# One quarter-wise transposed-token buffer, four output buffers and an earlier square pass in a fused attention and feed-forward kernel

**Profiler page.** One profiled execution on the slowest core, in us unless ns is written; L12 is line 12 of the kernel. 1 busy time (PEld: TensorE's weight loads), 2 busy tenths in 40 slices (PEclk: granted clock), 3 DMA queues, 4 the chain that ended last, 5 costly groups with the idle time before them and its releaser, 6 DMA issues.

```text
span 1811.3 us, 28752 instructions; the slowest of 8 cores (1781.7 to 1811.3 us)
## 1 busy us (share of the span) xinstructions
PE 1665.9 (92%) x11488; PEld 1121.1 (62%) x11488; DVE 623.2 (34%) x1106; ACT 624.3 (34%) x733; POOL 153.0 (8%) x285
## 2 busy tenths in 40 slices
PE   2988899999999999998999999998979899889895
PEld 2476754788885444444444444444868778778784
DVE  5444400001010000031543616545444445545545
ACT  3234310000000101022342524435656556656565
POOL 2000000000001000000000101111011111111110
PEclk9999999999999999999999999999988789999998
DMA  9965177535676854960142414869854645665635
GB/s 149 170 104 86 34 129 106 85 63 89 95 111 96 123 77 121 155 112 12 36 99 58 108 39 94 210 168 222 255 153 122 169 130 156 153 174 152 175 105 198
DMA packets 137042, 221.57 MB, mean 122 GB/s; under 512 B 89040, under 2 KB 103248, under 8 KB 124624
## 3 DMA queue, kind: packets, MB, share of 16 engines
q0 software_dynamic: 30688, 145.77, 41.0%
q1 hardware_dynamic: 106224, 73.98, 15.8%
HBM read 229.15 MB, written 75.50 MB: 168 GB/s over the span
## 4 chain that ended last, share of the span: by engine, by line
PE 80%; DMA 6%; DVE 5%; issue 5%; ACT 3%; SPq 1%; POOL 0%; DVEq 0%; ACTq 0%; POOLq 0%
PE ps_g L546 25%; PE ps_g L580 12%; PE ps_m L712 10%; PE ps_f L726 10%; PE ps_p L656 9%; PE ps_p L648 6%; PE ps_s L617 6%; DMA out<-ob 4%; ACT h1T L750 2%; DMA xf<-x_scr 1%; PE ps_t L534 1%; DMA xb<-x 1%; DVE bnst L916 1%; PE ps_a L629 1%; ACT midT L870 1%
## 5 line engine op out<-in xcount | busy, mean ns | idle before, releaser
L546 PE MATMUL ps_g<-h1T,ws 128*128 128x512 bf16 (+1 forms) x2528 | 455.5, 344 | 20.7 <-ACT h1T L750 20.7
L546 PEld LDWEIGHTS ps_g<-h1T,ws 128*128 128x128 bf16 x2528 | 251.7, 100 | 223.0 <-issue 24.5
L712 PE MATMUL ps_m<-h2T,ud_sb 128*128 128x256 bf16 x2048 | 268.2, 289 | 47.9 <-ACT midT L870 46.9
L870 ACT ACTIVATE midT<-ps_m 128x1024 bf16<-128x1024 f32 x256 | 251.9, 1020 | 138.7 <-PE ps_m L712 137.0
L726 PE MATMUL ps_f<-ud_sb,midT 128*128 128x256 bf16 x2048 | 260.8, 284 | 2.4 <-DVE f_raw L1100 2.4
L712 PEld LDWEIGHTS ps_m<-h2T,ud_sb 128*128 128x128 bf16 x2048 | 210.2, 103 | 85.2 <-issue 50.8
L656 PE MATMUL ps_p<-wo_sb,oT 128*128 128x512 bf16 x1024 | 226.3, 381 | 9.4 <-DVE pb L970 8.4
L726 PEld LDWEIGHTS ps_f<-ud_sb,midT 128*128 128x128 bf16 x2048 | 208.8, 102 | 34.5 <-issue 2.6
L580 PE MATMUL ps_g<-wv,h1T 128*128 128x256 bf16 x2048 | 223.7, 273 | 0.0
L580 PEld LDWEIGHTS ps_g<-wv,h1T 128*128 128x128 bf16 x2048 | 200.4, 98 | 23.4
L656 PEld LDWEIGHTS ps_p<-wo_sb,oT 128*128 128x128 bf16 x1024 | 99.5, 98 | 129.5 <-issue 15.0
(11 more groups left out here) (74 smaller groups left out, 958.1 us busy)
## 6 DMA issues: line engine op xcount, KB each, us to landing
out<-ob POOLq DMA_DIRECT2D x56, 512.0 KB, 4.0
xb<-x POOLq DMA_DIRECT2D x32, 512.0 KB, 13.5
u<-x POOLq DMA_DIRECT2D x16, 1024.0 KB, 9.7
x_scr<-u POOLq DMA_DIRECT2D x16, 1024.0 KB, 4.9
xf<-x_scr SPq DMA_DIRECT2D x16, 1024.0 KB, 6.0
ud_sb<-ud_scr SPq DMA_DIRECT2D x16, 1024.0 KB, 13.8
xq<-x_scr POOLq DMA_DIRECT2D x56, 256.0 KB, 5.4
ws<-wq POOLq DMA_DIRECT2D x8, 1024.0 KB, 36.0
```

The lines of the kernel that those rows point to most:

```text
L546: i = tn.matmul(ps_g[n % 4][:, 0:width], ws[w][:, ct, :], h1T[cn][:, ct, lo:lo + width], start=(ct == 0), stop=(ct == CT - 1))
L712: i = tn.matmul(ps_m[h][:, mi, :], up_sb[gi][:, kt, mt, :], h2T[cn % 2][:, 2 * gi + kt, :], start=(kt == 0), stop=(kt == 1))
L870: s.activation(midT[gg % 2][:, 4 * h:4 * h + 4, :], ps_m[h][:], AF.Gelu).then_inc(s_gel.h, 1)
```

**Old kernel.**

| What | Value |
|---|---|
| time before, median of three | 1796.49 us |
| time of the profiled execution | 1812.91 us |
| its span, slowest core | 1811.3 us |
| spans of the eight cores | 1781.7 to 1811.3 us |
| PE busy over the span | 1665.9 us (92%) |
| ScalarE busy | 624.3 us (34%) |
| VectorE busy | 623.2 us (34%) |
| `ps_m` matmuls (up), line 712 | 2048, 268.2 us, idle before them 47.9 us |
| `ps_f` matmuls (down), line 726 | 2048, 260.8 us, idle before them 2.4 us |
| `ob` stores from issue to landing, median | 4.0 us |

**Computes.**

```python
# x: (8, 2048, 4096); every core has one of the 8 sequences
x = x + layernorm(attn(layernorm(x)))   # one head, q, k, v of width 1024, then Wo to 4096
x = x + layernorm(ffn(layernorm(x)))    # 16 blocks of 256 channels, after a permutation

def ffn(x):
    t = x[:, perm].reshape(tokens, 16, 256)
    t = einsum('bhd,hdm->bhm', t, up)      # up:   (16, 256, 1024)
    t = gelu(t, approximate=False)
    t = einsum('bhm,hmd->bhd', t, down)    # down: (16, 1024, 256)
    return t.reshape(tokens, 4096)[:, argsort(perm)]
```

**Change tried.** One buffer `h2T` takes the place of two. It is overwritten by quarters: a quarter of the next chunk's transposes is issued when the four steps that read it are done, and TensorE waits for quarters. `xf` has two buffers in place of one, `ob` four in place of two. The two `h2_norm` of a chunk move from after steps 1 and 8 to after steps 5 and 6. The loads of weights 6 to 13 are no longer split by a transpose, and tile 3 is loaded ahead of them. In attention, `sq_x` goes between the two halves of `sq_a`, and `attn_norm`, `x1_half` and `small_x` move by a column group.

```diff
...
     kT = sb("kT", [128, 8, S], BF16, KT)
     junk = sb("junk", [128, 1024], BF16, M + 4352)
 
-    h2T = [sb("h2T0", [128, CT, 256], BF16, KT),
-           sb("h2T1", [128, CT, 256], BF16, A3)]
-    xf = sb("xf", [128, C], BF16, X5)
+    h2T = sb("h2T", [128, CT, 256], BF16, KT)
+    xf = [sb("xf0", [128, C], BF16, X5), sb("xf1", [128, C], BF16, A3)]
     ud_at = ([KT + 16 * KB, KT + 24 * KB] + [A + i * 8 * KB for i in range(12)]
              + [R + 8 * KB, R + 16 * KB])
     ud_sb = [sb(f"ud_sb{g}", [128, 4096], BF16, ud_at[g]) for g in range(G)]
...
     dn_sb = [ud_sb[g][:, 2048:4096].rearrange("p (m n) -> p m n", m=8) for g in range(G)]
     f_raw = sb("f_raw", [128, 2, C], BF16, A3 + 16 * KB)
     midT = [sb(f"midT{i}", [128, 8, 256], BF16, R + i * 4 * KB) for i in range(2)]
-    ob = [sb(f"ob{i}", [128, 1024], F32, R + (24 + 4 * i) * KB) for i in range(2)]
+    ob = [sb(f"ob{i}", [128, 1024], F32,
+             (R + 24 * KB if i < 2 else A3 + 8 * KB) + 4 * (i % 2) * KB) for i in range(4)]
     obl = [sb(f"obl{i}", [128, 1024], F32, A + i * 4 * KB) for i in range(8)]
     xq = [sb(f"xq{i}", [128, 1024], BF16, M + 256 + i * 2 * KB) for i in range(2)]
     xql = [sb(f"xql{i}", [128, 1024], BF16, A + (32 + i * 2) * KB) for i in range(8)]
...
         s_r3 = sem("rstd3")
         s_n3 = sem("nmr3")
         s_wf = [sem(f"wf{g}") for g in range(G)]
-        s_xf = sem("xf_in")
+        s_xf = [sem(f"xf{i}_in") for i in range(2)]
         s_h2 = sem("h2")
-        s_h2T = sem("h2T_in")
+        s_h2T = [sem(f"h2T_in{b}") for b in range(4)]
         s_up = sem("up_made")
         s_gel = sem("gelu")
         s_dn = sem("dn_made")
...
         s_add = sem("added")
         s_xq = [sem(f"xq{i}_in") for i in range(2)]
         s_xql = [sem(f"xql{i}_in") for i in range(8)]
-        s_os = [sem(f"ob{i}_stored") for i in range(2)]
+        s_os = [sem(f"ob{i}_stored") for i in range(4)]
         s_osl = sem("obl_stored")
 
 
...
                             n = 8 * cn + j
                             g.wait_ge(s_add.h, n + 1)
                             g.dma_start(out=out_h[t * 128:(t + 1) * 128, lo:lo + 1024],
-                                        in_=ob[n % 2][:]).then_inc(s_os[n % 2].h, 16)
+                                        in_=ob[n % 4][:]).then_inc(s_os[n % 4].h, 16)
                             if j + 2 < 8:
                                 load_xq(cn, j + 2)
 
...
 
                 def load_xf(t):
 
-                    if t >= 1:
-                        sy.wait_ge(s_h2T.h, 16 * t)
+                    if t >= 2:
+                        for b in range(4):
+                            sy.wait_ge(s_h2T[b].h, 32 * (t // 2))
                     sy.wait_ge(s_x1s[t % 2].h, 16 * (t // 2 + 1))
-                    sy.dma_start(out=xf[:], in_=x1_hh[t]).then_inc(s_xf.h, 16)
-
-                def h2_transpose(t):
+                    sy.dma_start(out=xf[t % 2][:], in_=x1_hh[t]).then_inc(s_xf[t % 2].h, 16)
+
+                def h2_transpose(t, b):
+
                     sy.wait_ge(s_h2.h, t + 1)
-                    if t >= 4:
-
-                        sy.wait_ge(s_up.h, 32 * (t // 2 - 1))
-                    sy.dma_start_transpose(h2T[t // 2 % 2][:, :, (t % 2) * 128:(t % 2 + 1) * 128],
-                                           xf[:]).then_inc(s_h2T.h, 16)
+                    if t >= 2:
+
+                        sy.wait_ge(s_up.h, 32 * (t // 2 - 1) + 8 * b + 8)
+                    sy.dma_start_transpose(
+                        h2T[:, 8 * b:8 * b + 8, (t % 2) * 128:(t % 2 + 1) * 128],
+                        xf[t % 2][:, b * 1024:(b + 1) * 1024]).then_inc(s_h2T[b].h, 16)
 
                 for t in range(4, T):
                     load_q(t)
...
                 sy.wait_ge(s_ud.h, 16 * 32)
                 load_wf(0)
                 load_wf(1)
-                h2_transpose(0)
+                for b in range(4):
+                    h2_transpose(0, b)
+
+                sy.wait_ge(s_av.h, 32)
                 load_xf(1)
-
-                sy.wait_ge(s_av.h, 32)
                 for gi in range(2, 6):
                     load_wf(gi)
-                h2_transpose(1)
+                for b in range(4):
+                    h2_transpose(1, b)
                 load_xf(2)
+                load_xf(3)
 
                 sy.wait_ge(s_p.h, 128)
-                for gi in range(6, 10):
-                    load_wf(gi)
-                h2_transpose(2)
-                for gi in range(10, 14):
+                for gi in range(6, 14):
                     load_wf(gi)
 
                 sy.wait_ge(s_x1.h, T)
...
                 sy.wait_ge(s_x1s[0].h, 16 * 8)
                 sy.wait_ge(s_sqq.h, 4)
                 load_wf(15)
-                load_xf(3)
-                for t in range(3, T):
-                    h2_transpose(t)
-                    if t + 1 < T:
-                        load_xf(t + 1)
+                for cn in range(1, 8):
+                    if cn >= 2:
+                        load_xf(2 * cn)
+                        load_xf(2 * cn + 1)
+                    for b in range(4):
+                        h2_transpose(2 * cn, b)
+                        h2_transpose(2 * cn + 1, b)
 
                 def piece(cn, j):
                     t = 2 * cn + j % 2
...
                     sy.dma_start(out=out_h[t * 128:(t + 1) * 128, lo:lo + 1024],
                                  in_=obl[j][:]).then_inc(s_osl.h, 16)
                 sy.wait_ge(s_osl.h, 16 * 8)
-                for i in range(2):
-                    sy.wait_ge(s_os[i].h, 16 * 28)
+                for i in range(4):
+                    sy.wait_ge(s_os[i].h, 16 * 14)
 
 
             @blk.tensor
...
                         cn, gi = divmod(gg, 16)
                         if cn == 0:
                             tn.wait_ge(s_wf[gi].h, 16)
-                        if gi == 0:
-                            tn.wait_ge(s_h2T.h, 32 * (cn + 1))
+                        if gi % 4 == 0:
+                            tn.wait_ge(s_h2T[gi // 4].h, 32 * (cn + 1))
                         for h in range(2):
                             if gg >= 1:
                                 tn.wait_ge(s_gel.h, 2 * (gg - 1) + h + 1)
...
                                 mt = 4 * h + mi
                                 for kt in range(2):
                                     i = tn.matmul(ps_m[h][:, mi, :], up_sb[gi][:, kt, mt, :],
-                                                  h2T[cn % 2][:, 2 * gi + kt, :],
+                                                  h2T[:, 2 * gi + kt, :],
                                                   start=(kt == 0), stop=(kt == 1))
                             i.then_inc(s_up.h, 1)
                     if gg >= 1:
...
                                      AF.Identity).then_inc(s_ave.h, 1)
 
 
-                def sq_a(t):
-                    for q in range(4):
+                def sq_a(t, qs):
+                    for q in qs:
                         if 4 * t + q >= 1:
                             s.wait_ge(s_sqa.h, 4 * t + q)
                         s.wait_ge(s_pe.h, 8 * t + 2 * q + 2)
...
                         t = b + tt
                         if cn < 4 and tt < 3:
                             exp(4 * cn + tt + 1)
-                        sq_a(t)
+                        sq_a(t, (0, 1))
                         if 1 <= t < 15:
                             sq_x(t - 1)
+                        sq_a(t, (2, 3))
 
 
                 def gelu(gg, h):
...
                         if n == 0:
                             s.wait_ge(s_x1s[1].h, 16 * 8)
                             s.wait_ge(s_sqq.h, 8)
-                        if n >= 2:
-                            s.wait_ge(s_os[n % 2].h, 16 * (n // 2))
-                        dst = ob[n % 2]
+                        if n >= 4:
+                            s.wait_ge(s_os[n % 4].h, 16 * (n // 4))
+                        dst = ob[n % 4]
                     s.activation(dst[:], f_raw[:, j % 2, lo:lo + 1024], AF.Identity,
                                  bias=cc4[:, t:t + 1], scale=rstd4[:, t:t + 1]).then_inc(s_fin.h, 1)
 
...
                                            op0=ALU.mult, op1=ALU.mult).then_inc(s_n3.h, 1)
 
                 def h2_norm(t):
-                    v.wait_ge(s_xf.h, 16 * (t + 1))
+                    v.wait_ge(s_xf[t % 2].h, 16 * (t // 2 + 1))
                     v.wait_ge(s_n3.h, t + 1)
-                    v.tensor_scalar(out=xf[:], in0=xf[:], scalar1=rstd3[:, t:t + 1],
+                    v.tensor_scalar(out=xf[t % 2][:], in0=xf[t % 2][:], scalar1=rstd3[:, t:t + 1],
                                     scalar2=nmr3[:, t:t + 1], op0=ALU.mult,
                                     op1=ALU.add).then_inc(s_h2.h, 1)
 
...
                             if t >= 1:
                                 if cq == 1:
                                     small_a(t - 1)
-                                if cq == 3:
+                                if cq == 2:
```

(14 more changed lines are left out.)

**Outcome.** New time over old: 0.957, so faster.

The changed kernel takes 1721.66 us (median of four, 1720.13 to 1728.32). Its ratio to the kernel before is 0.957, interval 0.9512 to 0.9627; 1728 us was predicted. The ratios, and the times of the experiments, leave disturbed runs out, so a ratio can differ from one of the medians given.

What follows compares the result with a forecast made beforehand. The prediction took TensorE to bound the feed-forward stage at 56 us a chunk. From 1796 us it subtracted 60 (buffers), 6 (first chunk end) and 2 (attention), giving 1728 us, range 1712 to 1752.

Steps and rivals of the forecast that it cites:

- What bounds the stage: Feed-forward stage: TensorE bounds it, a chunk of 16 steps needing 56 us where the chain shows 64.6 us.
- The cause is the pair of output buffers: Feed-forward chunk ends: ScalarE's third output piece waits for the first store; four buffers return nearly 8.6 us seven times, 60 us.
- The single transposed buffer costs nothing: Feed-forward stage: no cost if quarters land in time, the last rewritten after step 16, wanted about 42 us later.
- The feared case: Feed-forward transposes: each quarter as slow as a whole one, one after another, 18 us waiting seven times, 1854 us; slower 0.03.
- The first chunk end, 6 us for the late transpose: First feed-forward chunk end: of 6.8 us lost over the late transpose, about 6 us comes back through earlier tile loads.
- Attention, 2 us: Attention stage: the reordering there was taken as 2 us of gain.

**Why the prediction was right, and where its reasons were not.**

**The main cause.** In the kernel before, almost every chunk end of the feed-forward stage lost about 8.6 us of 64.6, because two things met: only two output buffers, and the next tile's whole transpose, which ran beside the first two output stores. The first two stores of a chunk took 7.1 to 10.0 us to land, where in the changed kernel, with no transpose beside them, they take 2.9 to 6.5 us. ScalarE waited for it, GELU stood behind ScalarE, and TensorE waited 43 to 52 us in all, by core; after such a wait it ran at half its clock for up to 3.6 us, which cost about 1.8 us more. The changed kernel removes both causes, and the seven chunks behind the first fall from some 453 us to 392.9.

Either part by itself removes most of the loss. Four buffers put into the kernel before (with one load of weights left out to make room) gave a ratio of 0.9754, some 44 us of 1796; in the seven chunks it is some 36 us on cores 0 to 3. All of the change but the buffers gave 0.9712, some 52 us, of which 40 in the seven chunks and the rest ahead of them. Both together gave 0.957, some 77 us, of which 60 in the seven chunks. So the two parts overlap by some 16 us there, since either one removes part of the same wait. (The intervals of the ratios reach 10 to 14 us either way, so the chunks' own times are the better measure of it.) That the traffic matters by itself was shown with the next tile's load and transposes cut down and two buffers kept: 0.9848, some 27 us. With the transposes alone cut down nothing was gained (0.9961), since the reload of 1 MB behind them then ran beside the second store.

**What bounds the stage: right.** The prediction took the stage as TensorE's, 56 us a chunk, and the rest as loss. Afterwards the stage takes 452.7 us, where 128 steps of 3.5 us are 448, and a chunk between the first and the last takes 55.9 us.

**"The cause is the pair of output buffers", 60 us: the size was right, the cause half of it.** The prediction read the whole stall off the chain and gave it to the buffers. The seven chunks did give back 60 us, but put back to two in the changed kernel the buffers cost only 23.7 us, and four in the kernel before bring some 36 us of the 60. The rest came from the next tile's traffic, whose new place the prediction priced at nothing. The kernel before already held the clue: in its last chunk, which prepares no next tile, the third output piece waited 4.46 us, where in the others it waited 8.5 to 10.6 (core 7).

**"The single transposed buffer costs nothing": right, for the reason given.** TensorE never waits for it. Made to wait for the whole buffer at a chunk's start, it waits 29.0 us in seven waits, and the kernel takes 1761.44 us (one run), 39.8 us more. The feared case, each quarter as slow as a whole transpose, didn't come: a quarter landed in 5.5 us (median), a whole one in 9.3.

**The first chunk end, 6 us for the late transpose: somewhat too large.** From 1300 to 1320 us TensorE was busy 16.67 us before and 20.00 us after: 3.3 us in that stretch on the profiled cores. The whole first chunk took 60.3 to 65.4 us before and takes 59.1 to 60.7 now, some 4 us less on average; with the old order in attention put back it took 57.6 to 58.8.

**Attention, 2 us: too small.** The old order put back costs about 5.3 us (1726.99 us), and the feed-forward stage then starts some 8 us later. It lets VectorE wait 26.0 us, in place of 1.4, for the squares of x1, which stand behind four squares of attention on ScalarE.

The total came out right since the loss per chunk was read rightly from the chain, whatever its causes, and the change removed both. That it removed the second one was luck as far as the prediction goes: by its reasoning the buffers alone would have brought the 60 us, and they brought some 36.

How much of the 40 us in the seven chunks belongs to the place of the transposes and how much to the place of the reloads was not taken apart. Moving the two normalizations alone, later in the kernel before, made it slightly slower (1.0107): the traffic met later stores, and the second transpose came too late, 20.3 us in seven waits.

**What to carry to other kernels.**

When an engine waits for a store, look at what else the DMA queues carry between its issue and its landing before giving the whole wait to the number of buffers; a chunk without that traffic, such as the last one here, is a free control. More buffers and a quieter moment can remove parts of the same wait, so price them together, not as a sum. When one transfer is cut or moved, ask what goes out in its place. A single buffer overwritten in parts can pay for the room, as long as its reader waits part by part.

**What the runs showed of the hardware.**

Stores from GpSimd's queue were slowed by what SyncE's queue carried: 512 KB freed its buffer in 3.1 us with a short transpose ahead of it, in 9.3 us behind a whole one, and in 10.4 us beside a 1 MB load. The Trainium skill, "DMA: Bandwidth & Descriptors", section "Issuing engines are not separate DMA queues", says that DMAs from different engines run on the same 16 DMA engines and interleave. The traces here agree with it: with a whole transpose beside the store ScalarE waited 10.59 us for it, without one 4.46 us.

A wait of TensorE cost more than its length. In the kernel before it sat idle for 6.89 us up to 1625.72 us and was granted 0.50 of its clock (1.2 GHz) for the next 3.57 us, in which it did 16 matmuls that take 1.75 us at 1.00. From 1631 to 1674 us it had 1.00 (2.4 GHz) again.

Cutting one transfer short can bring the next one forward into the same spot: with three quarters of the transposes left out the ratio was 0.9961, no gain, since the reload took the transpose's place beside the second store.
